# Two mixing stages with layer norm: mean of squares in four 32-column tiles, inverse deviations spread through HBM, scaling three pairs behind

### What does this kernel compute?

```python
for l in range(L):                       # L = 2, H = 128, sequences of 64 columns, 256 of them
    bx = jnp.einsum('bsh,gh->bsg', x, B_W[l]) + B_b[l]
    dx = jnp.einsum('bsh,gh->bsg', x, D_W[l]) + D_b[l]
    _, hs = jax.lax.scan(step, h0, jnp.swapaxes(bx, 0, 1))   # tanh recurrence
    hs = jnp.swapaxes(hs, 0, 1)
    y = jnp.einsum('bsh,gh->bsg', hs, C_W[l]) + C_b[l] + dx
    x = _layernorm(x + y, ln_w[l], ln_b[l])
```

### Which lines change?

In both mixing stages the mean is now a product with a 128 x 32 matrix in plain float32, one for each 128 tokens, and the four of a tile write to four groups of 32 partitions of one bank: 1,024 means on 4 x 256 places. ScalarE takes ln and exp of 128x256, the sync engine stores four of the partitions (4 KB) to an HBM scratch tensor, waits, and loads them back with a broadcast to 128 partitions (512 KB) over the states that are used up. VectorE now evicts y with its bias to SBUF, ScalarE squares from there, and VectorE scales 128x1024 in SBUF three pairs later. The rounded halves are gone. TensorE is one step ahead of the evictions, with four banks for y.

```diff
--- before.py
+++ after.py
@@ -123,6 +123,7 @@
         m.nc, m.a, m.out, m.sem, m.F32, m.I32 = nc, a, out, sem, F32, I32
         m.ALU, m.ACT, m.AX = mybir.AluOpType, mybir.ActivationFunctionType, mybir.AxisListType
         m.apart = sem("apart")
+        m.scratch = nc.dram_tensor("scratch", (LAYERS, COLS // 4, 4 * CHUNKS), F32, kind="Internal").ap()
         m.const = sb("const", [128, C_END])
         m.wt = sb("wt", [128, NW, 128])
         m.experts = sb("experts", [128, LAYERS, EXPERTS + 1, HID + 1])
@@ -140,6 +141,8 @@
         m.ones = sb("ones", [128, 1])
         m.flag = sb("flag", [1, 1], I32)
         m.ring = sb("ring", [128, 2, NT])
+        m.rstd = sb("rstd", [128, 2, CHUNKS])
+        m.mean32 = sb("mean32", [128, 32])
         m.warm = m.ring[:, 0, :].rearrange("p (k n) -> p k n", n=CHUNKS)
         m.gap = m.ring[:, 1, 0:CHUNKS]
 
@@ -232,6 +235,7 @@
             dve.wait_ge(const_in, 16)
             for n, c in enumerate((C_MEAN64, C_MEAN128)):
                 dve.tensor_copy(m.mean_r[:, n, :], m.const[:, c:c + 128])
+            dve.tensor_copy(m.mean32[:, :], m.const[:, C_MEAN128:C_MEAN128 + 32])
             dve.wait_ge(turned, 1)
             dve.tensor_copy(m.wt[:, W_Q:W_PROJ + 1, :].rearrange("p n c -> p (n c)"), m.bank[0][:, :]).then_inc(taken, 1)
             dve.wait_ge(small, 1)
@@ -1093,85 +1097,99 @@
     sem, ALU, ACT = m.sem, m.ALU, m.ACT
     CPT = NT // BROWS
     STEPS = COLS // CPT
+    PAIR = CPT * CHUNKS
+    LAG = 3
     hs = m.big2[:, :].rearrange("p (c n) -> p c n", n=CHUNKS)
     x = m.x1
-    b_y, b_v = [m.bank[n] for n in (0, 1, 2, 3, 6, 7)], m.bank[4:6]
+    b_y, b_v = m.bank[0:4], m.bank[4:6]
     w_c, w_d = m.wt[:, W_C0 + layer, :], m.wt[:, W_D0 + layer, :]
+    mean = m.mean32[:, :]
     bias = m.dvec[:, D_C0 + layer:D_C0 + layer + 1]
     M = Names()
     M.mixed, M.squared, M.variance, M.log = (sem(f"mix{layer}_" + n) for n in ("mixed", "squared", "variance", "log"))
-    M.rstd, M.written, M.rounded, M.rest = (sem(f"mix{layer}_" + n) for n in ("rstd", "written", "rounded", "rest"))
-    square = m.ring
-
-    rstd = (m.wt[:, W_Q:W_PROJ + 1, :].rearrange("p n c -> p (n c)"), m.const[:, C_MEAN64:C_MEAN64 + NT])
+    M.rstd, M.evicted, M.scaled = (sem(f"mix{layer}_" + n) for n in ("rstd", "evicted", "scaled"))
+    M.sent, M.spread = sem(f"mix{layer}_sent"), [sem(f"mix{layer}_spread{n}") for n in range(4)]
+    square = ((m.ring[:, 0, :], m.ring[:, 1, :]),
+              (m.wt[:, W_Q:W_PROJ + 1, :].rearrange("p n c -> p (n c)"), m.const[:, C_MEAN64:C_MEAN64 + NT]))
+    rstd = m.rstd
+    rstd_all = m.scratch[layer]
     at = lambda s: slice(CPT * s, CPT * s + CPT)
     rows = lambda p: slice(BROWS * p, BROWS * p + BROWS)
     half = lambda p: slice(64 * p, 64 * p + 64)
     by_col = lambda v: v.rearrange("p (c r) -> p c r", r=BROWS)
+    pair = lambda v, s: v[:, PAIR * s:PAIR * s + PAIR]
 
     def y_of(s, p):
 
-        return b_y[HALF * (s % 3) + p][:, :]
+        return b_y[HALF * (s % 2) + p][:, :]
 
     with m.nc.Block() as block:
         @block.tensor
         def _(pe):
-            def slot(s):
+            def products(s):
+                at_least(pe, M.evicted, HALF * (s - 1))
+                for p in range(HALF):
+                    if layer == 0:
+                        pe.matmul(y_of(s, p), m.wt[half(p), W_D0, :], m.u[half(p), at(s), :], start=True, stop=False)
+                    else:
+                        pe.matmul(y_of(s, p), w_d, x[:, at(s), rows(p)], start=True, stop=False)
+                for p in range(HALF):
+                    pe.matmul(y_of(s, p), w_c, hs[:, at(s), rows(p)], start=False, stop=True).then_inc(M.mixed, 1)
+
+            def statistics(s):
+                at_least(pe, M.squared, HALF * s + HALF)
+                at_least(pe, M.log, s - 1)
+                for p in range(HALF):
+                    for c in range(CPT):
+                        last = pe.matmul(b_v[s % 2][32 * c:32 * c + 32, rows(p)], mean,
+                                         square[s % 2][p][:, BROWS * c:BROWS * c + BROWS], start=True, stop=True)
+                last.then_inc(M.variance, 1)
+
+            for s in range(-1, STEPS):
+                if within(s + 1, STEPS):
+                    products(s + 1)
                 if within(s, STEPS):
-                    for p in range(HALF):
-                        at_least(pe, M.rest, HALF * s + p + 1)
-                        at_least(pe, M.log, HALF * s + p - 1)
-                        mean_product(m, pe, b_v[p][:, :], 1, p).then_inc(M.variance, 1)
-                if within(s + 2, STEPS):
-                    at_least(pe, M.written, HALF * s)
-                    for p in range(HALF):
-                        if layer == 0:
-                            pe.matmul(y_of(s + 2, p), m.wt[half(p), W_D0, :], m.u[half(p), at(s + 2), :],
-                                      start=True, stop=False)
-                        else:
-                            pe.matmul(y_of(s + 2, p), w_d, x[:, at(s + 2), rows(p)], start=True, stop=False)
-                    for p in range(HALF):
-                        pe.matmul(y_of(s + 2, p), w_c, hs[:, at(s + 2), rows(p)], start=False, stop=True)\
-                            .then_inc(M.mixed, 1)
-            for s in range(-2, STEPS):
-                slot(s)
+                    statistics(s)
 
         @block.scalar
         def _(act):
-            def slot(s):
+            act.preload_act_table_set("natural_log_exp_and_others")
+            for s in range(-1, STEPS):
                 for p in range(HALF):
-                    if within(s, STEPS):
-                        at_least(act, M.variance, HALF * s + p + 1)
-                        at_least(act, M.written, HALF * s + p - 1)
-                        act.activation(rstd[p], b_v[p][:, :], ACT.Ln, bias=m.eps[:, :]).then_inc(M.log, 1)
-                        act.wait_ge(M.log, HALF * s + p + 1)
-                        act.activation(rstd[p], rstd[p], ACT.Exp, scale=-0.5).then_inc(M.rstd, 1)
-                for p in range(HALF):
-                    if within(s + 2, STEPS):
-                        at_least(act, M.mixed, HALF * (s + 2) + p + 1)
-                        at_least(act, M.rest, HALF * (s + 1) + p + 1)
-                        act.activation(square[:, p, :], y_of(s + 2, p), ACT.Square, bias=bias).then_inc(M.squared, 1)
-            act.preload_act_table_set("natural_log_exp_and_others")
-            for s in range(-2, STEPS):
-                slot(s)
+                    if within(s + 1, STEPS):
+                        at_least(act, M.evicted, HALF * (s + 1) + p + 1)
+                        at_least(act, M.variance, s)
+                        act.activation(by_col(square[(s + 1) % 2][p]), x[:, at(s + 1), rows(p)], ACT.Square)\
+                            .then_inc(M.squared, 1)
+                if within(s, STEPS):
+                    at_least(act, M.variance, s + 1)
+                    at_least(act, M.sent, 16 * (s - 1))
+                    act.activation(rstd[:, s % 2, :], b_v[s % 2][:, 0:CHUNKS], ACT.Ln, bias=m.eps[:, :]).then_inc(M.log, 1)
+                    act.wait_ge(M.log, s + 1)
+                    act.activation(rstd[:, s % 2, :], rstd[:, s % 2, :], ACT.Exp, scale=-0.5).then_inc(M.rstd, 1)
+
+        @block.sync
+        def _(sp):
+            for s in range(STEPS):
+                sp.wait_ge(M.rstd, s + 1)
+                sp.dma_start(rstd_all[s].rearrange("(c n) -> c n", n=CHUNKS), rstd[0:128:32, s % 2, :]).then_inc(M.sent, 16)
+                sp.wait_ge(M.sent, 16 * (s + 1))
+                at_least(sp, M.scaled, s - 3)
+                sp.dma_start(pair(m.big2, s), rstd_all[s].partition_broadcast(128)).then_inc(M.spread[s % 4], 16)
 
         @block.vector
         def _(dve):
-            def slot(s):
+            for s in range(-1, STEPS + LAG):
                 for p in range(HALF):
                     if within(s + 1, STEPS):
-                        at_least(dve, M.squared, HALF * (s + 1) + p + 1)
-                        at_least(dve, M.variance, HALF * s + p + 1)
-                        dve.tensor_copy(m.halves[:, 0, p, :], square[:, p, :]).then_inc(M.rounded, 1)
-                        at_least(dve, M.rounded, HALF * (s + 1) + p + 1)
-                        dve.tensor_tensor(m.halves[:, 1, p, :], square[:, p, :], m.halves[:, 0, p, :].bitcast(m.F32),
-                                          ALU.subtract).then_inc(M.rest, 1)
-                    if within(s, STEPS):
-                        at_least(dve, M.rstd, HALF * s + p + 1)
-                        dve.scalar_tensor_tensor(x[:, at(s), rows(p)], by_col(y_of(s, p)), bias, by_col(rstd[p]),
-                                                 ALU.add, ALU.mult).then_inc(M.written, 1)
-            for s in range(-2, STEPS):
-                slot(s)
+                        at_least(dve, M.mixed, HALF * (s + 1) + p + 1)
```

(7 more changed lines are left out.)

### What does the profiler show before the change?

How to read it: one execution, slowest core, us unless ns; L and a number is a source line. 1 busy time by engine, 2 the same in 40 slices (tenths; PEclk the granted TensorE clock), 3 DMA queues, 4 the chain that set the end, 5 groups by cost and what they waited for, 6 DMA issues and landing times. The chain is left out here.

```text
span 867.2 us, 19802 instructions
## 1 busy us (share of the span) xinstructions
PE 762.8 (88%) x7025; PEld 502.2 (58%) x7025; DVE 462.6 (53%) x730; ACT 525.6 (61%) x975; POOL 241.6 (28%) x263
## 2 busy tenths in 40 slices
PE   2589889889888777899989989999899979799997
PEld 1366656656655543888864439888645522266664
DVE  3488888888888558300008980000068844345555
ACT  1356656656655448666648996666478856545442
POOL 0876776776775000000000000000000026522220
PEclk9899999999999989899989998999899989899999
DMA  2610100000000000000000000000000000001111
GB/s 58 160 27 15 23 14 12 23 14 12 12 0 2 2 0 0 1 0 0 0 1 2 1 0 0 1 0 0 1 0 1 0 2 0 1 12 49 37 41 57
DMA packets 26131, 12.59 MB, mean 15 GB/s; under 512 B 19324, under 2 KB 24938, under 8 KB 26090
## 3 DMA queue, kind: packets, MB, share of 16 engines
q1 hardware_dynamic: 25946, 11.58, 4.9%
q10 hardware_dynamic: 144, 0.46, 0.2%
HBM read 7.84 MB, written 4.19 MB: 14 GB/s over the span
## 5 line engine op out<-in xcount | busy, mean ns | idle before, releaser
L991 PE MATMUL bank<-big,wt 128*128 (+1 forms) x704 | 139.1, 281 | 5.7 <-DVE ring L963 5.7
L896 POOL CAST halves<-big 128x512 fp32r<-128x512 f32 x16 | 9.7, 609 | 442.4 <-ACT big L884 442.4
L1024 ACT ACTIVATE big<-bank,dvec 128x128 f32 x256 | 94.0, 367 | 50.8 <-PE bank L985 42.0
L699 ACT ACTIVATE big<-bank 128x1024 f32<-128x1024 f32 x64 | 65.6, 1025 | 85.0 <-PE bank L520 85.0
L991 PEld LDWEIGHTS bank<-big,wt 128*128 128x128 f32 x704 | 109.7, 197 | 6.6 <-DVE ring L963 6.6
L985 PE MATMUL bank<-big,wt 128*128 (+1 forms) x504 | 109.0, 298 | 0.4
L968 DVE TENSOR_TENSOR ring<-big,entry 128x128 f32<-128x128 f32 x4 | 1.2, 294 | 190.9 <-ACT big L1024 190.7
L510 PE MATMUL bank<-big 32*64 32x256 f32 x1024 | 71.2, 393 | 29.5 <-POOL big L749 26.4
L621 DVE TENSOR_REDUCE big<-bank 128x16 f32<-128x1024 f32 x64 | 77.7, 1214 | 22.2 <-PE bank L510 22.2
L985 PEld LDWEIGHTS bank<-big,wt 128*128 128x128 f32 x504 | 75.6, 189 | 20.6 <-issue 14.1
L803 PE MATMUL bank<-halves,mean_r 128*128 128x512 f32 x192 | 71.8, 480 | 16.6 <-DVE halves L898 6.8
(11 more groups left out here) (140 smaller groups left out, 1306.1 us busy)
## 6 DMA issues: line engine op xcount, KB each, us to landing
big<-in_x SPq DMA_DIRECT2D x32, 128.0 KB, 2.3
out<-big SPq DMA_DIRECT2D x32, 128.0 KB, 1.7
const<-in_consts ACTq DMA_DIRECT2D x1, 450.0 KB, 4.2
wt<-in_L_tok_qkv_w SPq DMA_DIRECT2D x16, 2.0 KB
wt<-in_L_tok_qkv_w SPq DMA_DIRECT2D x4, 32.0 KB
wt<-in_L_attn_A_W SPq DMA_DIRECT2D x1, 128.0 KB
wt<-in_L_attn_B_W SPq DMA_DIRECT2D x1, 128.0 KB
wt<-in_L_attn_C_W SPq DMA_DIRECT2D x1, 128.0 KB
```

The source lines that it names most:

```text
L699: act.activation(probs_t[:, gq % 2].rearrange("p a c n -> p a (c n)"), m.psum[:, 2 * (gq % 2):2 * (gq % 2) + 2, :], ACT.Exp).then_inc(S.ex ...
L991: pe.matmul(bank[g][par], w_b[g], x, start=True, stop=False)
L1024: act.activation(state_at(k, g), bank[g][par], ACT.Tanh, bias=bias).then_inc(ready[g], 1)
```

### What were the times without the change?

| | |
|---|---|
| Time, median of 3 runs | 870.62 us (870.32 to 871.57) |
| Profiled execution: its time, its span | 869.48 us, 867.2 us |
| Granted TensorE clock, mean | 0.964 |
| Mixing stage of layer 0, first product to last scaling | 451.58 to 521.03 us |
| Mixing stage of layer 1, first product to last scaling | 624.76 to 702.15 us |
| 465 to 525 us: busy PE, DVE, ACT | 54.90, 50.65, 54.06 us of 60 |
| 630 to 700 us: busy PE, DVE, ACT | 67.79, 55.65, 59.40 us of 70 |
| DVE on 128x512 in these stages: cast, subtract (SBUF), scale from PSUM | 0.42, 0.69, 0.75 us |
| ACT on 128x512: square, ln, exp | 0.68, 0.67, 0.63 us |
| DVE tensor_tensor on 128x1024 in the attention stage (L624) | 1.23 us |
| DMA in both stages | none to speak of (0 to 3 GB/s) |

### What was predicted before the run?

TensorE bounds layer 1, the DMA chain layer 0: 15 x (3.3 - 3.9) + 3 = -6 us and 15 x (3.95 - 4.36) + 3 = -3 us, together -9 us, so 862 us, range 853 to 882.

### Faster or slower?

The kernel needs nearly the same time, 0.42% more.

The changed kernel takes 874.22 us (median of 5 runs, 872.38 to 875.77) against 870.62 us (median of 5, 868.92 to 871.57): a ratio of 1.0042, with a 95% interval of 1.0024 to 1.006. It is slower by 0.4%. The profiled execution took 872.38 us with a span (first to last instruction) of 869.8 us (867.2 before).

What follows compares the result with a forecast made beforehand.

Steps and rivals of the forecast that it cites:

- TensorE sets the pace: Mixing stages: TensorE bounds the steps; after the change ScalarE and VectorE take about 2.2 to 2.6 us and stop counting.
- The step terms: Layer 1 mixing step: TensorE needs about 3.95 us in place of 4.36, with 0.5 us counted for the mean.
- Layer 0: Layer 0 mixing step: TensorE falls from about 3.5 to 3.1 us, the step from 3.90 to 3.3; stage -6 us.
- The chain of store and load turns over in 3.3 us: Mixing stages: store, wait and load take about 3.3 us a step, under TensorE in layer 1, above it in layer 0.
- About 9 us in place of 6: End of both mixing stages: draining through the chain and a scaling takes about 9 us, not 6; +3 us each.
- Strongest way to the other side: Mixing steps: store waits for load; turnover of 5 us gives +32 us (903), 4.2 us near 878; slower: chance 0.31.
- The time of a load: Mixing stages' DMA chain: the 512 KB load alone takes 3 us; the nearest row was 4.2 us for 450 KB.

### Why was the prediction wrong?

I forecast 862 us, 9 us less than before, and measured 874.22, 3.6 us more. The main cause of the slower time is the drain of the two mixing stages: from the last group of state products to the last scaling they take 13.75 and 13.65 us in place of 8.75 and 8.64, 10.0 us in all, while the steps gave back 7.6 us. With the last two pairs of each stage kept on the chip and nothing else altered, the drains fell to 10.06 and 9.96 us and the kernel took 0.9958 times (0.9944 to 0.9972) the time before.

- TensorE sets the pace: right after the change. ScalarE is then busy 26 us of 54 and VectorE 30 in layer 1 (630 to 684 us), TensorE all 54. Without any DMA the steps were 3.54 and 4.20 us, as with it.
- The step terms: mis-sized. Layer 1: forecast 3.95 us, measured 4.20. In a kernel that takes only a quarter of the means, by full 128 x 128 products and so with no change of tile shape, this step was 3.88 us: the changes into and out of 32-column tiles cost up to 0.32 us a step. I had left them out, since I took 0.65 us for 32 records of the attention stage as the whole price.
- Layer 0: I took 3.5 us for TensorE before the change and 3.1 after it, and measured 3.55. The 3.5 was too low. In the kernel with a quarter of the means the step was 3.42 us with a mean of 0.44, which leaves 2.98 for the other products; with the 0.92 us of the old mean (4.36 less twice 1.72 in layer 1) that makes 3.90, the whole step of before (an estimate). So TensorE was full there too, and the changes of shape account for only 0.13 us (3.55 against 3.42). Up to the last group of state products I had -9 us in layer 0 and -6 in layer 1 and got -5.35 and -2.26, a miss of 7.4 us.
- The Trainium skill's page "TensorEngine Tiling (Array Packing)", section "Key Properties", states that changing the tiling mode drains TensorE. The traces agree in direction, with 0.32 us a step in layer 1 and 0.13 in layer 0.
- The chain of store and load turns over in 3.3 us and so, above the 3.1 us of TensorE, sets the pace of layer 0: wrong. Taking all DMAs away left the step there at 3.54 us against 3.55. The chain kept up with 3.55 and its turnover was never the limit.
- "About 9 us in place of 6" for the drain: right in kind, mis-sized. I put it at +3 us a stage and it was +5.0. After the last exp come 1.1 us until the sync engine is free of the pair before, 2.6 us for the last store up to the next issue (1.6 in the steady steps, 507.91 to 509.51), 3.7 for the load and 1.2 for the scaling. I had not counted that the two last pairs follow one another within 0.9 us through one chain, so that the last one waits for the sync engine and its store takes 1 us longer. Without stores and loads the drain was 8.45 us, near the 8.75 of the kernel before; with the load freed from its wait for the store 12.09.
- "Strongest way to the other side", a turnover of 4.2 to 5 us in every step for 878 to 903 us: the wrong place. The side was right, but the cost sits at the end of the stages, twice, and not in the sixteen steps.
- The time of a load: forecast 3 us, measured 3.5 to landing. The Trainium skill's page "DMA: Bandwidth & Descriptors", section "Anatomy of one DMA — SWDGE (gpsimd) path", fits 2.0 us + bytes / 436e3 to a DMA issued by gpsimd, which would be 3.2 us for 512 KB, an estimate. The trace has 3.5 for loads that the sync engine issued.

The sum of the misses: 7.4 us in the steps and 4.0 in the drains make 11.4, which leads from -9 to +2.4 us, nearly all of the 2.6 between the spans. So the larger part of the miss is in the steps, while the kernel is slower than before by its drains. The longer pause of TensorE did not slow what follows by its clock: in the 24 us after the stage of layer 0 the granted clock was 0.86 before and after. The medians differ by 3.6 us; what makes the other 1 us is open. The profiled execution was the shortest of the five, and the mean granted clock over the five was 0.954 to 0.960 against 0.964 in the profiled one before.

### What carries over to other kernels?

A latency that a lag hides in every step comes back at the end of each stage that is closed by a barrier: price the steady step and the drain in two separate sums, and let the last pairs take the short way even where it costs more work. Relieving engines that don't set the pace (here 55 us of ScalarE and 29 us of VectorE) is not a gain by itself; it counts where such an engine would be next. In layer 0 before the change ScalarE was busy 36.75 us in ten steps of 3.90 (470 to 509 us), about 3.7 a step, so TensorE could not have come down to 3.55 with ScalarE as it was (an estimate; no run leaves it so). A group of narrow tile products between full ones costs its records and its two changes of shape.

### What did the runs show of the hardware?

- In layer 1 a group of sixteen records in 128 x 32 tiles between 128 x 128 products cost 0.32 us a step more than four full records in its place: distances between the starts of groups of 1.82, 1.81 and 0.57 us against 1.72, 1.72 and 0.44. The first two are groups whose products did not differ. In layer 0, where 64-row products follow, it was 0.13 us (3.55 against 3.42).
- Sixteen records of 128 columns in 32-column tiles took 0.57 us up to the next group; four full ones took 0.44, so sixteen one after another would take 1.76. The four tiles ran side by side.
- A broadcast load of one 4 KB row of HBM to 128 partitions (512 KB) landed in 3.5 us (median of 32). Two issued 1.02 us apart released their scalings 1.66 us apart in layer 0, and two issued 1.03 us apart in layer 1 released theirs 1.78 us apart. That is 295 to 316 GB/s, an estimate, if the transfers' data follow without a gap.
- From the issue of the 4 KB store to the issue that waited for it there were 1.6 us in steady steps, and 2.6 us (513.44 to 516.05) where a 512 KB load had been issued 0.4 us before on the same queue (2.60 in layer 1).
- With loads at 110 to 156 GB/s a step was at most 0.01 us longer than without them (3.55 against 3.54 us, and 4.20 in both).
